# Q, K and V computed transposed and stacked by DMA, heads gathered by DMA, in a fused attention and feed-forward layer

**Profile.** One profiled execution on the slowest core, in us unless ns is written; L12 is line 12 of the kernel. 1 busy time (PEld: TensorE's weight loads), 2 busy tenths in 40 slices (PEclk: granted clock), 3 DMA queues, 4 the chain that ended last, 5 costly groups with the idle time before them and its releaser, 6 DMA issues.

```text
span 365.7 us, 5989 instructions
## 1 busy us (share of the span) xinstructions
PE 349.3 (96%) x2192; PEld 274.3 (75%) x2192; DVE 221.0 (60%) x462; ACT 170.5 (47%) x313; POOL 121.4 (33%) x104
## 2 busy tenths in 40 slices
PE   7998999999999989999999999999999999999992
PEld 3886876776677656677778788888888888888882
DVE  2777678868447787744579554344345345357766
ACT  4567436585536747874351643342243342223332
POOL 9615334322342225766810244322444421000000
PEclk9999999999999999999999999999999999999999
DMA  7600000000000292000000330222220100001102
GB/s 242 231 2 0 2 5 5 4 2 4 2 2 4 101 342 83 4 5 0 2 2 0 120 118 30 82 86 86 86 81 22 69 0 2 0 0 60 51 35 86
DMA packets 8920, 18.80 MB, mean 51 GB/s; under 512 B 960, under 2 KB 2240, under 8 KB 8896
## 3 DMA queue, kind: packets, MB, share of 16 engines
q1 hardware_dynamic: 7328, 15.34, 12.0%
q10 hardware_dynamic: 1568, 3.15, 2.5%
HBM read 16.12 MB, written 2.10 MB: 50 GB/s over the span
## 4 chain that ended last, share of the span: by engine, by line
PE 88%; DVE 6%; DMA 3%; ACT 1%; issue 1%; SPq 1%; DVEq 0%
PE bank L401 78%; PE bank L450 5%; PE bank L536 3%; DMA wqkv_raw<-w_qkv 1%; DMA QT<-max_rows 1%; PE bank L581 1%; PE bank L555 1%; DVE KT L246 1%; DVE KT L245 1%; DVE qkv_rows L916 1%; PE bank L495 1%; SPq L271 1%; DVE stats L1104 0%; DVE y L1102 0%; DVE neg_max L938 0%
## 5 line engine op out<-in xcount | busy, mean ns | idle before, releaser
L401 PE MATMUL bank<-x1T_hi,gate_up_hi 128*128 128x512 f32 x176 | 68.6, 390 | 0.5 <-issue 0.5
L401 PE MATMUL bank<-x1T_hi,gate_up_lo 128*128 128x512 f32 x176 | 68.5, 389 | 0.0
L401 PE MATMUL bank<-x1T_lo,gate_up_hi 128*128 128x512 f32 x176 | 68.5, 389 | 0.0
L764 ACT ACTIVATE probs<-bank 128x512 f32<-128x512 f32 x96 | 50.5, 601 | 32.6 <-PE bank L401 32.5
L345 POOL TENSOR_SCALAR_AFFINE_SELECT probs<-probs 128x1024 f32<-128x1024 f32 x32 | 35.0, 1094 | 63.0 <-ACT probs L764 62.9
L1061 DVE TENSOR_TENSOR val<-silu_g,bank 128x512 f32<-128x512 f32 x22 | 15.1, 688 | 60.0 <-PE bank L401 58.0
L380 POOL TENSOR_TENSOR gate_up_lo<-gate_up_raw,gate_up_hi 128x1024 fp32r<-128x1024 f32 x11 | 27.2, 2479 | 63.1 <-ACT gate_up_hi L775 63.1
L846 ACT ACTIVATE sign<-val 128x512 bf16<-128x512 f32 x22 | 13.9, 632 | 60.2 <-DVE val L1061 60.2
L946 DVE TENSOR_REDUCE neg_max<-bank 128x2 f32<-128x512 f32 x64 | 40.9, 679 | 1.4 <-PE bank L401 1.4
L401 PE MATMUL bank<-KT,QT 128*128 128x512 f32 (+1 forms) x128 | 39.7, 410 | 1.8 <-DVE KT L246 1.8
L401 PEld LDWEIGHTS bank<-x1T_hi,gate_up_hi 128*128 128x128 f32 x176 | 33.0, 188 | 7.6 <-issue 0.9
(11 more groups left out here) (106 smaller groups left out, 608.4 us busy)
## 6 DMA issues: line engine op xcount, KB each, us to landing
gate_up_raw<-w_gate_up SPq DMA_DIRECT2D x11, 512.0 KB, 3.4
w_down_raw<-w_down SPq DMA_DIRECT2D x11, 256.0 KB, 3.6
x<-x_tok ACTq DMA_DIRECT2D x1, 2048.0 KB, 11.5
out<-y SPq DMA_DIRECT2D x8, 256.0 KB, 2.0
wqkv_raw<-w_qkv SPq DMA_DIRECT2D x4, 384.0 KB, 5.2
xT_raw<-xT SPq DMA_DIRECT2D x1, 1024.0 KB, 4.9
wo_raw<-w_o ACTq DMA_DIRECT2D x1, 1024.0 KB, 5.1
xT_raw<-xT SPq DMA_DIRECT2D x4, 128.0 KB, 5.3
```

The costliest lines, as they stand in the source:

```text
L401: return nc.tensor.matmul(out, lhsT, rhs, start=start, stop=stop, skip_group_check=shared)
L764: nc.scalar.activation(dst, src, ACT.Exp, scale=SCALE).then_inc(exp_done, 1)
```

**Old kernel.**

| | us |
|---|---|
| median of 3 runs (lowest to highest) | 367.64 (367.45 to 369.29) |
| the profiled execution: its own time | 367.45 |
| its span in the trace | 365.7 |
| TensorE (PE) busy | 349.3 (96%) |
| VectorE (DVE) busy | 221.0 (60%) |
| ScalarE (ACT) busy | 170.5 (47%) |
| GpSimd (POOL) busy | 121.4 (33%) |

**Computes.**

```python
q = (x @ Wq + bq).reshape(b, t, 32, 16).transpose(0, 2, 1, 3)
k = (x @ Wk + bk).reshape(b, t, 8, 16).transpose(0, 2, 1, 3)     # v likewise
k = jnp.repeat(k, 4, axis=1); v = jnp.repeat(v, 4, axis=1)
scores = jnp.einsum('bhqd,bhkd->bhqk', q, k) * 0.25 + causal_mask
attn = jax.nn.softmax(scores, axis=-1)
out = jnp.einsum('bhqk,bhkd->bhqd', attn, v)
out = out.transpose(0, 2, 1, 3).reshape(b, t, d) @ Wo + bo
x = layernorm(x + out)
gate, up = (x / 128) @ w_gate.T, (x / 128) @ w_up.T
inter_q = trunc(clip(silu(gate) * up * 128, -128, 127))           # int8
x = layernorm(x + trunc(clip(inter_q @ w_down.T * 128, -128, 127)))
```

**Modification.** Q, K and V are computed with the weights stationary, so that they come out transposed, in 6 chunks of 128 columns for each half (512 tokens, two batches). ScalarE and VectorE write the high and low part of a chunk, and DMAs from SBUF to SBUF place their rows in `QT` and `KT`; V alone is transposed by TensorE. A step's output stays transposed; DMAs gather numerators and row sums of two steps into `o_raw` and `o_sum`, which are normalised per chunk of 128 channels. The steps go group by group with both batches of a half (`at`). Five chunks are computed ahead of the steps, the other seven between them (`CHUNK_AT`); the projection of the first half stands in the steps from 32 to 35.

```diff
-    LAG2, LAGV, LAGT = 6, 8, 9
+    LAG2, LAGV = 6, 8
+    COLUMN = (D, 0, D + P, P, 2 * P, 3 * P)
+    QCHUNK = (1, 3, 4, 5)
+    SEQ = [(0, 0), (0, 1), (0, 2), (0, 3), (0, 4), (0, 5), (1, 0), (1, 2), (1, 1), (1, 3), (1, 4), (1, 5)]
+    UPFRONT = 5
+    CHUNK_AT = {1: 5, 5: 6, 6: 7, 10: 8, 13: 9, 17: 10, 21: 11}
+    PROJECT_AT = {32: 0, 33: 1, 34: 2, 35: 3}
+    def o_at(ch):
+        return UNIT * ch + UNIT - 1 + LAGV + 3
+    def at(s):
+        return s // HSTEPS, s % HSTEPS // 2, s % 2
...
         # SyncE's queue
+            def stack_k(n, gh):
+                half = STACKED[n][0]
+                sp.wait_ge(chunk_hi, n + 1)
+                rows = slice(W4 * gh, W4 * gh + W4)
+                for r in (0, 2, 1):
+                    if r == 1:
+                        sp.wait_ge(chunk_lo, n + 1)
+                    src = (t_lo if r == 1 else t_hi)[rows, n % 2, :]
+                    for a in range(2):
+                        sp.dma_start(KT[half][W4 * a + r:W4 * a + W4:4, a, 4 * gh:4 * gh + 4, :].bitcast(F32),
+                                     src.bitcast(F32)).then_inc(k_in[gh], 16)
+            def stack_q(n):
...
+                for r in range(3):
+                    if r == 2:
+                        sp.wait_ge(chunk_lo, n + 1)
+                    src = (t_lo if r == 2 else t_hi)[:, n % 2, :]
+                    sp.dma_start(QT[r:P:4, pairs, :].bitcast(F32), src.bitcast(F32)).then_inc(q_in[dc % 2], 16)
             def maxima(u):
...
-                for j in range(2):
-                    for r in range(2):
-                        row = W4 * j + EXTRA + r
-                        sp.dma_start(QT[row:row + 1, 2 * g0:2 * g0 + UH // 2, cols].bitcast(F32),
-                                     max_rows[j:UH:2, u % 2, r, :].bitcast(F32)).then_inc(max_in, 16)
+                for r in range(2):
+                    row = 3 + 32 * r
+                    sp.dma_start(QT[row:row + W4 + 1:W4, pairs, :].bitcast(F32),
+                                 max_rows[:, u % 2, r, :].bitcast(F32)).then_inc(max_in[u % 2], 16)
+            def outputs(group):
...
+                sp.dma_start(o_raw[rows, ch % 2, :], o_cols[0:P:2, group % 2, :]).then_inc(o_in[ch % 2][gi], 16)
+                sp.dma_start(o_sum[rows, ch % 2, :], o_cols[1:P:2, group % 2, :]).then_inc(o_in[ch % 2][gi], 16)
+            key_ones(0)
+            stack_k(0, 0)
+            stack_q(1)
+            stack_k(0, 1)
+            stack_q(2)
+            stack_q(3)
...
+                if i == 23:
+                    sp.wait_ge(acc_done, len(SEQ))
+                    sp.dma_start(wo_raw[:, :, :], w_o.rearrange("(c p) n -> p c n", p=P)).then_inc(wo_in, 16)
+                    sp.wait_ge(st_done, 3 * HSTEPS)
+                    sp.dma_start(bo_rows[:, :], b_o.partition_broadcast(P)).then_inc(bo_in, 16)
+                    sp.dma_start(x1[:, :, :], x_tok.rearrange("(t p) d -> p t d", p=P)).then_inc(x1_in, 16)
         # TensorE
+            def products(e, c):
+                o = bank[chunk_bank(e)][:, :]
+                cols = slice(COLUMN[SEQ[e][1]], COLUMN[SEQ[e][1]] + P)
+                mm(o, wh[:, c, cols], xh[:, c, :], c == 0, False)
+                mm(o, wl[:, c, cols], xh[:, c, :], False, False)
+                last = mm(o, wh[:, c, cols], xl[:, c, :], False, c == C - 1)
...
-            def transpose_stacks(tt):
-            def transpose_o(s):
-            def transpose_ot(tt):
...
+            chunk(2)
+            chunk(3)
+            transpose_v(0)
+            chunk(4)
+            for i in range(STEPS + LAGV):
                 if i < STEPS:
                     scores0(i)
...
+                if i in CHUNK_AT:
+                    chunk(CHUNK_AT[i])
+                if i in PROJECT_AT:
+                    pe.wait_ge(*reader[0])
+                    project(PROJECT_AT[i], range(C))
...
+            for tt in range(TTH, TT):
+                project(tt, range(C - 1))
+            for tt in range(TTH):
+                transpose_x1(tt)
+            for tt in range(TTH, TT):
+                project(tt, range(C - 1, C))
+            for k in range(2):
+                gate_up(k, 0, k, None)
+            for tt in range(TTH, TT):
+                transpose_x1(tt)
+            pe.wait_ge(x1_hi, TT)
+            pe.wait_ge(x1_lo, TT)
         # ScalarE: slot_free(act, n) waits until the DMAs of stacked chunk n - 2 have landed
+            def high(e):
...
+                    slot_free(act, n)
+                    nc.scalar.activation(t_hi[:, n % 2, :], src, ACT.Identity, bias=bias).then_inc(chunk_hi, 1)
         # VectorE
+            for e in (0, 1, 3):
+                low(e)
+            values(0)
+            low(4)
+            for i in range(STEPS + LAGV):
+                if i < STEPS:
+                    maxima0(i)
...
+                for ch in range(2 * C - 1):
+                    if i == o_at(ch):
+                        normalise_o(ch)
```

More of the change, by code:

```diff
@@ L74, in layer, with region, tile, keep @@
         bank = [ctx.enter_context(nc.psum_tensor(f"bank{i}", [P, BANK], F32)) for i in range(8)]
+        ffn_bank = [bank[i] for i in (4, 5, 3, 6, 0, 1, 2, 7)]
+        SIZE = 53200 * 4
+        ctx.enter_context(nc.sbuf_tensor("arena", [P, SIZE // 4], F32))
+        base = nc.sbuf_base - SIZE
+        used = [0]
+        def region(size):
+            start = base + used[0]
+            used[0] += size
+            assert used[0] <= SIZE
+            return start
+        def tile(name, shape, dt, start):
+            return nc.alloc_sbuf_tensor_at(name, shape, dt, offset=start)
+        def keep(name, shape, dt):
+            size = 2 if dt is BF16 else 4
+            for n in shape[1:]:
+                size *= n
+            return tile(name, shape, dt, region(-(-size // 32) * 32))
+        KB = 1024
         identity = keep("identity", [P, P], F32)
@@ L87, in layer @@
         shift = keep("shift", [P, TT], F32)
[L88 to L143, removed]
+        r_x = region(16 * KB)
@@ new lines, in layer @@
+        xh = tile("xT_hi", [P, C, HALF], F32R, r_x)
+        xl = tile("xT_lo", [P, C, HALF], F32R, r_x + 8 * KB)
+        guh = tile("gate_up_hi", [P, 2, 2, C, P], F32R, r_x)
+        gul = tile("gate_up_lo", [P, 2, 2, C, P], F32R, r_x + 8 * KB)
+        r_k0 = region(32 * KB)
+        r_o0 = region(16 * KB)
+        r_v = region(8 * KB)
+        r_w = region(24 * KB)
+        r_t = region(8 * KB)
+        r_o = region(8 * KB)
+        r_oc = region(4 * KB)
+        r_q = region(32 * KB)
+        r_k1 = region(32 * KB)
@@ new lines, in layer @@
+        r_p = region(18 * KB)
+        KT = [tile("KT", [P, 2, KV, HALF], F32R, r) for r in (r_k0, r_k1)]
+        QT = tile("QT", [P, H // 2, HALF], F32R, r_q)
+        v_ones = tile("v_ones", [P, TT * KV, HD, 2], F32, r_v)
+        wh = tile("wqkv_hi", [P, C, QKV], F32R, r_w)
+        wl = tile("wqkv_lo", [P, C, QKV], F32R, r_w + 12 * KB)
+        wo_raw = tile("wo_raw", [P, C, D], F32, r_w)
+        woh = tile("wo_hi", [P, C, D], F32R, r_w + 8 * KB)
+        wol = tile("wo_lo", [P, C, D], F32R, r_w + 16 * KB)
@@ new lines, in layer @@
+        x_raw = [tile("xT_raw", [P, C, HALF], F32, r_k1 + (12 + 8 * k) * KB) for k in range(2)]
+        oh = [tile("oT_hi", [P, C, HALF], F32R, r) for r in (r_o0, r_q)]
+        ol = [tile("oT_lo", [P, C, HALF], F32R, r + 8 * KB) for r in (r_o0, r_q)]
+        x1 = tile("x1", [P, TT, D], F32, r_k0)
+        gu_raw = tile("gate_up_raw", [P, 2, 2, C, P], F32, r_k0 + 16 * KB)
+        wd_raw = tile("w_down_raw", [P, 2, D], F32, r_k0 + 24 * KB)
+        bo_rows = tile("bo_rows", [P, D], F32, r_k0 + 28 * KB)
@@ new lines, in layer @@
+        x1h = [tile("x1T_hi", [P, C, HALF], F32R, r) for r in (r_o0, r_q)]
+        x1l = [tile("x1T_lo", [P, C, HALF], F32R, r + 8 * KB) for r in (r_o0, r_q)]
+        inter_q = tile("inter_q", [P, I_TILES, N], F32R, r_q + 16 * KB)
+        wdh = tile("w_down_hi", [P, I_TILES, D], F32R, r_w)
+        wdl = tile("w_down_lo", [P, I_TILES, D], F32R, r_w + 22 * KB)
+        y = tile("y", [P, 2, D], F32, r_v)
+        silu_g = tile("silu_g", [P, 2, BANK], F32, r_p)
+        val = tile("val", [P, 2, BANK], F32, r_p + 4 * KB)
@@ L147, in layer @@
+        mag = tile("mag", [P, 2, BANK], F32, r_p + 8 * KB)
+        floor_mag = tile("floor_mag", [P, 2, BANK], I16, r_p + 12 * KB)
+        sign = tile("sign", [P, 2, BANK], BF16, r_p + 14 * KB)
+        q_int = tile("q_int", [P, 2, BANK], BF16, r_p + 16 * KB)
         w_in = [sem(f"w_in{c}") for c in range(C)]
+        w2_in = [sem(f"w2_in{c}") for c in range(C)]
         x_in = [sem(f"x_in{c}") for c in range(C)]
-        x_batch1_in, x2_in = sem("x_batch1_in"), sem("x2_in")
-        bias_in, max_in, wo_in, x1_in = sem("bias_in"), sem("max_in"), sem("wo_in"), sem("x1_in")
+        x2_in, b_cols_in, bo_in, wo_in, x1_in = sem("x2_in"), sem("b_cols_in"), sem("bo_in"), sem("wo_in"), sem("x1_in")
@@ L181, in layer @@
         dve_step = sem("dve_step")
[L184 to L199, removed]
```

(248 more changed lines are left out.)

652 lines of the change are left out of this document (237 added, 415 removed).

**Predicted.** TensorE, busy for 96% of the span, was taken to bound the kernel. Terms of -34 (transposes), +1 (V's transposes), -5 (copy waits) and +16 (given back) made about -22 us: 345 us, range 333 to 355.

**After the run.** The kernel now needs 1.1% more time.

| | before | after |
|---|---|---|
| median of 4 runs (lowest to highest), us | 367.63 (367.45 to 369.29) | 371.37 (370.55 to 373.91) |
| span of the profiled execution, us | 365.7 | 368.6 |
| TensorE busy, us | 349.3 | 328.7 |
| VectorE busy, us | 221.0 | 219.7 |
| granted TensorE clock, mean | 0.998 | 0.967 |

The ratio is 1.0107, with a 95% interval of 1.0066 to 1.0149: slower by about 1%, where a gain of 22 us was forecast. TensorE did lose 20.6 us of busy time, but its idle time in the span rose from 16.4 to 39.9 us, and part of its work ran at a lower clock.

What follows compares the result with a forecast made beforehand.

Steps and rivals of the forecast that it cites:

- the price of a step of attention: In the attention loop: with its transposes gone, a plain step costs the 2.67 us of its 27 TensorE matmuls.
- DMA latency: Whole kernel: TensorE work that disappears should shorten the end, unless DMA latency takes its place; no size of its own.
- about 34 us of transposes: On TensorE: transposes go from token tiles (18.5 us), steps (11.8) and tiles ahead of the projection (3.5).
- 5 us of waits for copies: In the loop: waits for copies into KT after a tile's transposes, 1.4 us each, go; about 5 us saved.
- the first steps begin no earlier than before: At the start: issues on SyncE's queue and K transfers hold steps to about 29 us, giving back 5 us.
- V's transposes: On TensorE: V's new transposes add 1 us, taken off the saving.
- the loads standing ahead of maxima and gathers on one queue: Loads of output weights and x just ahead of maxima and outputs on their queue: perhaps 4 us given back.
- The opposite case named in the forecast: Four-step groups wait some 4 us for maxima, start stalls 10 us; with gathers' waits about 371 us; slower given 0.04.

**Why the prediction was wrong.**

**The main cause: reciprocals that had grown sixteenfold.** The step that failed is the price of a step of attention: the forecast set it at TensorE's 27 matmuls alone, 2.67 us, and named DMA latency as the only thing that could take the place of the vanished TensorE work. VectorE's new normalisation, which stands between the maxima of two steps, was in no term of the sum. Turning the outputs so that channels lie on the partitions repeats each softmax sum over the 16 rows of a head, and the kernel takes 8 reciprocals of 128x512 elements, 3.345 us each (26.8 us in all), where the kernel before took 32 of 128x8, 0.204 us each (6.5 us). VectorE's instructions run one behind the other, and five of the eight stand between one step's row maxima and the next. With copies in place of the reciprocals (the division left out) and nothing else changed the kernel took 355.5 us and not 371.4, 15.9 us less. With eight such reciprocals added to the kernel before, their results unused, it took 386.7 us and not 367.8, 18.9 us more. Those 15.9 us decide the sign: without the reciprocals the change is 3.2% faster (ratio 0.9676, interval 0.9627 to 0.9725).

**A busy share hid it.** VectorE was busy for 60% of the span both before and after. What counted was that a plain step of 2.9 us (maxima starting at 72.22 and 75.13 us) already holds 2.05 us of maxima on VectorE (0.69 and twice 0.68), so an instruction of 3.34 us can't hide in one: behind each of the first three TensorE stood for 2.36 us. After the first of these stalls it ran 3.7 us at a granted clock of 0.54, near the 1.2 GHz level; after the other two the clock stayed at 1.00. In a stretch of 12 steps with three reciprocals each of them cost 2.5 us. The Trainium skill says, in "VectorE: DVE Perf Modes", section "First, the fixed hardware budget", that the reciprocal is an iterative divide with a repeat count of 8. The trace agrees in kind: 3.342 us against 0.692 us for a multiplication of two tiles of the same size.

**The transposes themselves were read nearly rightly.** The forecast let about 34 us of transposes and 5 us of waits for copies go. Over the 12 steps from the third to the sixth group of maxima (a group is those of four steps, written together), with equal columns of Q, K and V products, the change took 51.95 us where the kernel before took 59.45, and 44.31 us with copies in place of the reciprocals. That is 15.1 us less, where the forecast's terms for this stretch add up to some 17 (an estimate: four tiles of transposes 9.4, the waits for their copies 3.3, with the 5 us spread over six tiles, and 12 steps at 0.37 us 4.4).

**The start was mis-sized.** The forecast let the first steps begin no earlier than before, at about 29 us, and gave back 5 us for it. An issue on SyncE's queue did take 0.6 us, and VectorE's first maxima did wait until all twelve K transfers had landed; they came at 31.31 us, against 30.18 in the kernel before. But TensorE, which had done the first scores by 25.2 us, waited 6.85 us for them and then ran 4.7 us at a granted clock of 0.50, the 1.2 GHz level; the low clock was in no term. Nor was it in the sum that five chunks of the products for Q, K and V stood ahead of the first maxima, where the kernel before had done the columns of six: that left one chunk, 12 matmuls at 0.23 us or 2.7 us, to the steps. By the third group of maxima, before the first reciprocal and after equal columns of Q, K and V products, the change was 3.4 us behind the kernel before (73.09 and 69.69 us), where the forecast's terms put it some 6 us ahead (an estimate: 9.4 us for four tiles of transposes, 1.7 for copies and 1.1 for three steps gained, 1 for V's transposes and 5 for the start given back). No run takes the start's loss away. With half of the first K stack issued on ScalarE's queue the median was 368.9 us, 2.5 us less, with times that overlap; the K transfers landed only 1.5 us earlier. How much of the start is issue time and how much the transfers' bytes stays open.

**The loads cost something, and the queue doesn't explain it.** The forecast gave 4 us to the loads standing ahead of maxima and gathers on one queue. A gather did take 8.64 us to land there, where the median is 2.9. But with the loads of output weights, bias and x on ScalarE's queue, on top of the copies and the split start, the kernel took 353.2 us, 2.3 us less than with the copies alone, and 3.1 us of lead were there before the loads began. The DMA engines were full (share 1.07, and 1.06 with the loads on SyncE's queue). Contention for the engines fits this, but it isn't shown: no run removed the bytes.

**What stays open.** The best of these runs, 353.2 us, is still 8 us above the forecast of 345. With the copies alone the excess is 10.5 us, and by the comparison above some 8 of it had come by the third group of maxima (at 72.02 us, 2.3 us behind the kernel before and not 6 ahead); no run split it further. The opposite case named in the forecast gave the right time, 371 us, by luck: its stall at the start is near what came, but it had every group of four steps wait some 4 us for its maxima's transfers, and TensorE waited 2.6 us for them in the whole run.

**What to carry to other kernels.**

When a change moves data to another layout, recount the elements per partition of every instruction that follows it, the cheap ones first: sums that are repeated over the rows of a head multiply the work of a reciprocal. Look at the order on an engine, not at its busy share: an instruction longer than the slack of one step stalls the engine that waits for what stands behind it, even when nobody needs its result soon. Taking reciprocals of the compact sums, before they are spread, suggests itself; no run here tried it.

**What the runs showed of the hardware.**

- A reciprocal of f32 on VectorE took 208 ns for 8 elements a partition and 3,342 ns for 512: (3342 - 208) / 504 = 6.2 ns for each further element (two sizes alone, the small one read from PSUM and the large one from SBUF), while a multiplication of two 512-element tiles took 692 ns in all.
- That multiplication took 1.46 to 1.51 us in the six of eight cases in which it ran beside GpSimd's mask (with the copies), and ended 0.54 us after the mask in each; the mask took up to 1.24 us and not 1.09. The Trainium skill says, in "Trainium Architecture — The Big Picture", section "What this means for kernel authors", that VectorE and GpSimd share a port pair under an exclusive lock. These times agree with that; no run here separates the lock from another cause.
- Of three stalls of 2.36 us, each after TensorE had been busy at a granted clock of 1.00, one was followed by 3.7 us at 0.54 and two by 1.00.
- Transfers from SBUF to SBUF landed in 2.6 to 2.9 us (the medians of the K stacks and gathers), but a gather took 8.64 us behind loads of 3.25 MB, with 1.5 MB more issued behind it, and 10.55 us in the run with copies. With the 3.25 MB on the other queue a group of maxima took 7.62 us, and the lead over the copies alone grew by 0.2 us.
